# A vision-transformer block: the last weighted sums with the product of h made ahead, four tiles for each of two engines, and eight equal loads

### What is the reference?

```python
h = h + _L0_attn_ref(_layernorm(h), ...)
x = _layernorm(h).reshape(-1, 256)                      # 800 tokens
shared = silu(x @ ws_gate) * (x @ ws_up) @ ws_down
scores = sigmoid(x @ gate_w.T)                          # 16 experts
topk_w, topk_idx = top_k(scores, 2)                     # 2 experts a token
topk_w = topk_w / (topk_w.sum(-1) + 1e-20) * 2.5
eo[e] = (silu(x @ w_gate[e]) * (x @ w_up[e])) @ w_down[e]
out = h + shared + sum over a token's two experts e of topk_w * eo[e]
```

### What does the change do?

- TensorE gets four tiles, 1, 3, 5 and 7, and VectorE four, 0, 2, 4 and 6. A fourth pair of diagonals is made in round 15 of the loop, and a fourth place in PSUM is used, `bank[1]`.
- TensorE makes the product of the identity and h for its four tiles at once, right behind the last expert product and ahead of the matmuls on zeros, and without waiting for a load. When a tile's rows are there, two products are left. Of the matmuls on zeros 32 are left of 38.
- SP's eight loads all take 96 rows, in the order of the tiles. ACT's load brings the other four rows of all eight tiles, so that every tile waits for it.

```diff
-BY_PE = (1, 6, 7)
-BY_DVE = (0, 2, 3, 4, 5)
-LOADS = (0, 1, 2, 6, 3, 7, 4, 5)
+BY_PE = (1, 3, 5, 7)
+BY_DVE = (0, 2, 4, 6)
 EVEN = 96
-FIRST = 2
-LAST_WARM = 38
+LAST_WARM = 32
...
         def wait_back(engine, t):
             engine.wait_ge(back_in[t], 16)
-            if t >= FIRST:
-                engine.wait_ge(back_rest, 16)
+            engine.wait_ge(back_rest, 16)
...
-            return (bank[2], bank[3], score_ps[:, 3, :])[n][0:TT, 0:DIM]
+            return (bank[2], bank[3], score_ps[:, 3, :], bank[1])[n][0:TT, 0:DIM]
...
-            for t in LOADS:
-                rows = slice(0, TT if t < FIRST else EVEN)
-                sp.dma_start(back[rows, t, :, :], by_token[rows, t, :, :]).then_inc(back_in[t], 16)
+            for t in range(TILES):
+                sp.dma_start(back[0:EVEN, t, :, :], by_token[0:EVEN, t, :, :]).then_inc(back_in[t], 16)
...
-            act.dma_start(back[EVEN:TT, FIRST:TILES, :, :], by_token[EVEN:TT, FIRST:TILES, :, :]).then_inc(back_rest, 16)
+            act.dma_start(back[EVEN:TT, :, :, :], by_token[EVEN:TT, :, :, :]).then_inc(back_rest, 16)
...
+            for n, t in enumerate(BY_PE):
+                nc.tensor.matmul(sum_ps(n), ident[0:TT, 0:TT], h[:, t, :], start=True, stop=False, skip_group_check=True)
             keep_busy(bank[0], LAST_WARM)
             pe.wait_ge(diag_ready, 2 * len(BY_PE))
             for n, t in enumerate(BY_PE):
                 wait_back(pe, t)
-                nc.tensor.matmul(sum_ps(n), ident[0:TT, 0:TT], h[:, t, :], start=True, stop=False)
-                nc.tensor.matmul(sum_ps(n), diag[:, 2 * n, :], back[:, t, 0, :], start=False, stop=False)
-                nc.tensor.matmul(sum_ps(n), diag[:, 2 * n + 1, :], back[:, t, 1, :], start=False, stop=True).then_inc(sum_done, 1)
+                nc.tensor.matmul(sum_ps(n), diag[:, 2 * n, :], back[:, t, 0, :], start=False, stop=False, skip_group_check=True)
+                nc.tensor.matmul(sum_ps(n), diag[:, 2 * n + 1, :], back[:, t, 1, :], start=False, stop=True,
+                                 skip_group_check=True).then_inc(sum_done, 1)
```

### What does the profiler show before the change?

The page is one execution under the profiler, slowest core; times in us unless marked ns, Lnnn a source line. Parts: engine busy times, 40 slices in busy tenths (PEclk is TensorE's granted clock), DMA queues, the critical chain, the costliest instruction groups (busy, mean ns, idle before and its releaser), DMA issues.

```text
span 172.8 us, 3992 instructions
## 1 busy us (share of the span) xinstructions
PE 157.8 (91%) x1337; PEld 116.0 (67%) x1340; DVE 103.8 (60%) x307; ACT 67.2 (39%) x183; POOL 78.4 (45%) x110
## 2 busy tenths in 40 slices
PE   7999999988989899999888987979999999999193
PEld 2777767655757577877765645969998888744061
DVE  6355368977989869886566353667744434420271
ACT  2001013634765577767352512423437455300001
POOL 8032336508774112565787730164666556570000
PEclk9999999999999999999999999999999999999969
DMA  5998999994799799996222328353555410003953
GB/s 149 379 389 217 431 424 423 423 426 123 320 426 423 232 330 412 406 394 223 75 73 75 105 63 232 103 152 112 157 169 153 139 29 0 4 0 77 220 163 109
DMA packets 16334, 37.86 MB, mean 219 GB/s; under 512 B 3722, under 2 KB 11434, under 8 KB 14908
## 3 DMA queue, kind: packets, MB, share of 16 engines
q1 hardware_dynamic: 12392, 24.04, 41.4%
q10 hardware_dynamic: 1556, 10.28, 14.8%
q0 software_dynamic: 2368, 3.30, 6.2%
HBM read 16.94 MB, written 21.00 MB: 220 GB/s over the span
## 4 chain that ended last, share of the span: by engine, by line
PE 74%; DVE 12%; DMA 5%; issue 4%; ACT 2%; POOL 1%; SPq 0%; POOLq 0%; ACTq 0%
PE bank L910 10%; PE bank L1184 8%; PE score_ps L1208 7%; PE bank L1188 6%; PE bank L1014 4%; PE bank L1041 4%; DMA vbd<-yt 4%; PE bank L1172 4%; PE bank L997 4%; PE bank L897 3%; DVE qr L673 3%; PE score_ps L977 2%; PE bank L1062 2%; PE score_ps L920 2%; PE bank L920 2%
## 5 line engine op out<-in xcount | busy, mean ns | idle before, releaser
L449 POOL DMA_INDIRECT yt<-qT,goal x28 | 27.3, 973 | 27.1 <-issue 13.6
L910 PE MATMUL bank<-weights,xp 128*100 128x256 f32 x96 | 21.7, 379 | 0.0
L383 POOL TENSOR_SCALAR ve<-mv 100x1 f32<-100x1 f32 x16 | 4.5, 279 | 33.9 <-DVE mv L649 33.8
L910 PEld LDWEIGHTS bank<-weights,xp 128*100 128x100 f32 x96 | 15.6, 167 | 4.7 <-issue 0.2
L1184 PE MATMUL bank<-xp,wexp 128*128 128x128 f32 x128 | 17.0, 276 | 0.2 <-ACT xp L598 0.2
L1208 PE MATMUL score_ps<-wexp,qs 128*128 128x256 f32 (+1 forms) x56 | 16.8, 384 | 0.0
L598 ACT COPY xp<-bank 128x256 f32<-128x256 f32 x28 | 10.3, 371 | 14.4 <-PE bank L1172 14.4
L1184 PEld LDWEIGHTS bank<-xp,wexp 128*128 128x128 f32 x128 | 15.5, 192 | 0.5 <-ACT xp L598 0.5
L897 PE MATMUL bank<-warm 128*128 128x512 bf16 x55 | 14.0, 410 | 1.6 <-DVE warm L658 1.2
L605 ACT ACTIVATE qb<-bank 128x128 f32<-128x128 f32 x28 | 7.8, 277 | 15.1 <-PE bank L1184 8.8
L1188 PE MATMUL bank<-wexp,xp 128*128 x48 | 12.3, 380 | 0.0
(11 more groups left out here) (144 smaller groups left out, 329.8 us busy)
## 6 DMA issues: line engine op xcount, KB each, us to landing
xg<-wexp ACTq DMA_DIRECT2D x1, 8995.0 KB, 25.4
xg<-wexp SPq DMA_DIRECT2D x1, 5397.0 KB, 15.1
wexp<-w_experts SPq DMA_DIRECT2D x2, 1920.0 KB, 10.3
kM<-xg SPq DMA_DIRECT2D x28, 128.5 KB, 2.2
wexp<-w_experts SPq DMA_DIRECT2D x1, 2304.0 KB, 11.7
xp<-x_patches SPq DMA_DIRECT2D x7, 300.0 KB, 6.7
vbd<-yt SPq DMA_DIRECT2D x6, 192.0 KB, 7.6
vbd<-early SPq DMA_DIRECT2D x8, 106.2 KB
```

Source lines behind the costliest of these rows:

```text
L449: nc.gpsimd.indirect_dma_start(out=yt[:, :], out_offset=bass.IndirectOffsetOnAxis(ap=goal[:, n:n + 1], axis=0), in_=yrows[:, n % YBUF, :], ...
L910: last = nc.tensor.matmul(bank[t % 2][0:TT, 0:DIM], xp[:, t, k * TT:(k + 1) * TT], wp[:, k, :], start=(k == 0), stop=(k == KP - 1))
```

### How long did it take before?

| what | us |
|---|---|
| median of 3 runs | 173.84 (173.74 to 174.68) |
| profiled execution, its own time | 174.83 |
| its span, first to last event of the program | 172.8 |
| time outside the span, 174.83 - 172.8 | 2.0 |
| last scatter of expert rows landed | 156.7 |
| first load of the last stage issued | 156.8 |
| first tile loaded and VectorE at work | 162.8 |
| TensorE at work on its first tile | 164.1 |
| last store issued | 170.3 |

### What was predicted before the run?

TensorE's half-clock sums were taken to bound the profiled execution, VectorE the median. Rows at 167.0 plus 0.13, 1.02, 0.45 and 2.50 gave 171.10 against 172.81, so 174.83 - 1.71 = 173.1 us; range 172.3 to 174.4.

### Faster or slower?

The kernel now needs 0.7% less time.

The changed kernel takes 173.22 us in the median of 15 runs, before 174.25 in 15 runs beside it; the ratio is 0.993 with a 95% interval of 0.9908 to 0.9952. So it is faster by 0.7%, some 1.2 us; the two medians differ by 1.03. Forecast were 173.1 us. When the changed kernel stood beside before once more (after_again), the ratio was 0.998 (0.9935 to 1.0025), an interval that takes in no change: the size of the gain is known to no better than half a per cent.

A forecast was written before the change was run, and what follows sets the result against it.

The forecast's parts named there:

- the step on the median: Last stage of before: at the median, 173.84 us, the clock held and VectorE set the end; gain against it 0.7 us.
- the sum: Last stage: tile 7's rows 167.0, start 0.13, two products 1.02, copy to store 0.45, end 2.50: 171.10, 1.71 less.
- the sum's 173.86: Profiled execution of before at full clock, VectorE's store last: 174.83 less 0.97 us, taken as the median.
- The text's own sign for it: Sign of being wrong: if VectorE did not set the median of before, the gain is nearer to 1.7 us.
- My lower bound: Last load's landing: 166.0 us if the eight equal loads kept 252 GB/s to their end; upper bound 167.4, 167.0 taken.
- The rival on even loads: Loads of the last stage become even to the end: last landing 166.0 to 166.8, 172.1 to 172.9 us; chance 0.26.
- the estimate from the Trainium skill: Loads spread over DMA engines by row count: fullest engine 56 pieces instead of 62, last landing 166.4, 172.5 us.
- The wait for ACT's larger load: On every tile: load of 64 KB instead of 48; tiles 0 and 1 may begin later, cost nothing at the end.
- the sign of being wrong that came with it: Loop before the last stage: last scatter after 156.9 would mean ACT's longer round delayed the loop.
- From the last store to the end: End of the kernel, store and SP's wait for it: 2.50 us, which no edit touches.
- Nothing for the products made ahead and for the fourth pair of diagonals: Products: TensorE's busy stretch ends 0.4 us later, off the path; diagonals: two ACT steps of 0.37 us, covered by idle time.
- The rivals on the clock: TensorE's last sums at half clock: early fall, tile 7, 174.0 us, 0.19; late fall, tiles 5 and 7, 175.1, 0.09.

The follow-up runs named there:

- before_warm51: The kernel before with 51 matmuls on zeros instead of 38, nothing else changed: 173.53 us, ratio 0.9937 to before.
- after_no_rest: The changed kernel without ACT's load of rows 96 to 99 and the waits for it: 171.49 us, one run.
- after_swapped: The changed kernel with the tiles swapped, TensorE summing 0, 2, 4, 6 and VectorE 1, 3, 5, 7: 173.23 us, ratio 0.996 to before.
- after_old_loads: The changed kernel with the old load sizes, 100 rows for tiles 0 and 1, ACT's load for tiles 2 to 7 alone: 174.46 us, ratio 1.0013 to before.
- after_stores96: The changed kernel with eight stores cut to 96 rows and one more store per queue for rows 96 to 99: 173.48 us, ratio 0.9958 to before.
- after_old_split: The changed kernel with TensorE on tiles 1, 6, 7, VectorE on five, old load order, 34 matmuls on zeros: 173.12 us, ratio 0.9894 to before.

### Why the prediction held, and which steps did not

The time, the sign and the clock of the profiled execution came out as forecast; the step on the median did not, and the sum held with two terms that cancel.

- **What bounds the profiled execution of before** was read rightly: TensorE at half clock, VectorE 0.97 us behind it as the next. before_warm51 shows that nothing else was needed to lift it, and that VectorE comes next.
- **"In the median execution the clock held and VectorE set the end"** is wrong. In 39 of 57 executions of before the clock had fallen. That the sum's 173.86 met the median of three, 173.84, was chance: it lies between the 173.58 of the other 18 and the 174.41 of the 39. This step made the difference between the 0.4% of the text and the measured 0.7%, and so between "no change" as the likeliest and "faster". The text's own sign for it came: the gain is larger than 0.7 us, though not the 1.7 of the sum. About half of the gain against the median is the kept clock, half the shorter stage behind it: with the clock kept, the changed kernel is 0.45 us faster (173.13 against 173.58).
- **The loads.** Forecast 10.2 us from the first issue to the last landing (167.0 - 156.79), measured 9.5. My lower bound was right in kind and I chose too near the upper one. The rival on even loads had the size, and the estimate from the Trainium skill ("DMA: Bandwidth & Descriptors", section "Why a DMA increments its semaphore by 16 and not by 1"), 166.4 or 9.6 us, was the best number of the text. The trace agrees with its count of engines: a load of 100 rows in before has ten increments of its semaphore behind an early eleventh, one of 96 rows sixteen, ACT's four behind an early fifth. It is not the whole story, though: by it the odd rows would cost 8 of 56 pieces, an estimate of 1.4 of 9.5 us on the engines that carry them, and after_no_rest shows 1.9, of which 1.1 is a delay of all sixteen.
- **The wait for ACT's larger load** I priced at nothing. That compares with the 48 KB of before, and there it may hold; but the load itself was the dearest thing in the stage, and I did not see it, because no row of before shows the stage without it.
- **The start of the stage** was taken as unchanged and came 0.63 us later by the kernel's beginning. It made up for the 0.7 us of the loads: the last load landed at 166.9 against a forecast of 167.0, the last product ended at 168.11 (167.52 + 0.59) against 168.15, and ACT's last store went at 168.56 against 168.60. The agreement of these three is luck. So is the sign of being wrong that came with it, the last scatter after 156.9: ACT's longer round has no part in it.
- **The path behind the loads** was read as the last load, a start and two products. In the trace it is tile 5's load and four products, with tile 7's rows 0.2 us ahead of TensorE; the sum loses little by it, because the two ways were nearly equally long.
- **From the last store to the end** I carried over 2.50 us; it was 2.77, and 2.48 in after_again. That no edit touches this term does not hold when the last stores come close together: after_swapped has 3.55.
- **Nothing for the products made ahead and for the fourth pair of diagonals** holds: TensorE was busy to 4.24 us after the first issue, 0.42 more than before, as the sum said. What the products made ahead gain on TensorE, 0.6 us, is not seen at the end.
- **The rivals on the clock.** It fell in 7 of 27 executions (0.28 were given) and then cost 0.5 us in the median. Three of the seven took 174.7 to 175.0 us, between the 174.0 of the early and the 175.1 of the late fall; none of them has a trace, so which fall it was is not known.

### What carries over to other kernels?

If an engine's clock may fall in a wait for data, look at the granted clock of many executions before taking the median for the state of the one profile at hand; filling the wait to its end was worth as much here as rebuilding the sums. A small transfer that is issued beside a large one and carries a few rows of every tile can delay them all: price it by leaving it out once. When the work behind the last loads gets shorter, look at what drains behind it: in the swapped kernel the stores took over, and the microsecond won on the engines was not a microsecond of the kernel.

### What did the runs show of the hardware?

- How often TensorE's clock fell went with the length of its gap, though the gap of one execution does not tell it: after 3.5 us of nothing it fell in the profile of before, and in most executions; after 1.7 us and products with pauses between them it was kept in the profile and in 20 of 27 executions. A gap of 1.98 us (after_old_loads) kept it in that profile and lost it in 9 of 11 executions; gaps of 1.74 (after_stores96) and 1.34 us (after_old_split) lost it in theirs.
- The three profiled executions that lost it between the first sums (before, after_old_split, after_stores96) are among those in which it had risen earliest at the kernel's start, at 3.99 to 4.12 us; in that of after_old_loads it had risen at 5.67. before_warm51 had it at 4.05 and kept it, with a gap of 0.34 us. So the moment of the rise, which no edit sets, may decide with the gap; three executions do not prove it.
- Twelve matmuls at the kernel's start took 4.20 us in one execution and 4.80 in another, over 14 executions 4.13 to 5.30, so that two equal kernels differ by up to a microsecond before they have done anything.
- One load of four rows a tile, 64 KB on ACT's queue beside eight loads of 192 KB on SP's, held the first of these back from 2.4 to 5.1 us and the last from 7.6 to 9.5 (one execution each; 4.7 to 5.2 and 8.9 to 9.5 in the eight with ACT's load). By GpSimd's queue, in four parts, it held the first back by nothing and the last by 0.9 us.
- 96-row stores raised the DMA share from 0.58 to 0.73 but the rate only from 176 to 200 GB/s, each in one microsecond of one execution.
